# Setup laid out anew in a graph kernel: x and h in pieces of 112 and 13 rows, padding and zeroing stores moved

## The chip, the cores and the metric

One core of one Trainium2 chip runs the whole program. The metric is device time in microseconds of one launch. Time before: 7617.77 us, the median of 3 runs (7603.9 to 7624.69).

## The reference

12,500 nodes with 128 features, 412,500 edges sorted by their end `dst`, 32 attributes and a weight for each edge. Two layers, each added to its input and normalised:

```python
# layer 0 (continuous filter)
h = x @ w_in + b_in                                   # [N, 64]
Wij = (ssp(f_ij @ w_f1 + b_f1) @ w_f2 + b_f2) * weight[:, None]
agg = segment_sum(h[idx_j] * Wij, idx_i, N)           # idx_i = pairlist[0] = src
x = layernorm(x + ssp(agg @ w_o1 + b_o1) @ w_o2 + b_o2)
# layer 1 (graph convolution with degree norm, batch norm, relu)
msg = (x @ W)[src] * (dinv[src] * dinv[dst])[:, None]
out = segment_sum(msg, dst, N) + b
x = layernorm(x + relu(batchnorm(out)))
```

## The kernel before, in words

The program has five stages with a barrier of all engines between them: setup, filter layer, node update, graph layer, norm and store. The change touches the first two. The order of the work on each engine is written out by hand; engines wait for one another through semaphores, and DMAs are issued from the queues of SyncE, ScalarE and GpSimd.

**Setup** (`setup_stages`). SyncE loads the indices src and dst (L356 to L361) and then x (L363) as 125 rows of 51,200 bytes, one DMA: node n lies in row n // 100. ScalarE issues the weights' loads and then four stores of zeros (L393 to L397) that set the padding rows (N to NT) of h_tab, h_parts, y_tab and y_parts. VectorE casts the indices, TensorE turns them (L503), VectorE copies them out (L584) and makes digits of them (L618 to L636). Then a loop over 25 batches (`staged`, NB = 25, each 4 x 125 nodes): ScalarE copies a batch of x (L406), TensorE turns it (L534), ScalarE copies it out (L420), TensorE multiplies with w_in after a bias product (L541, L543), ScalarE copies h out of PSUM (L425, L426), GpSimd and ScalarE split h into three bf16 parts (L468, L415, L471), and ScalarE issues the two stores of 125 rows (L430, L431). Two buffers of h alternate: the copy at L425 waits for the stores issued in the stage before, of the batch two earlier. In the same loop TensorE counts, after each second batch, how many edges fall into each of 98 buckets of 128 src nodes (L526, 34 products each time, HN = 12 times), from one-hot digits that VectorE makes (L653, L655) beside row digits (L675 to L681) and twin marks (L666, L668). GpSimd issues in the loop, after each split, four stores of zeros (L474) to the message table: it has 98 buckets of 4,608 rows, of which the last 768 (the hole) are zeroed, and of the last bucket all. At the end of the loop VectorE and TensorE fold the counts (L556, L558) and VectorE sets a flag (L746 to L749) which says whether the fast path of the later stages may run. Its limits are checked there: no bucket has over 4,608 rows, and none under 3,840.

**Filter** (`filter_stages`, the path with `_windows`). 403 groups of 1,024 edges. SyncE loads the attributes, dst rows, weights and a window of h for each group (L889, L898, L893, L903). TensorE, ScalarE and VectorE work out the messages and each message's row in its bucket (its rank among the edges seen so far), and GpSimd scatters eight times 128 rows per group (L1476). The row buffer of a group is used again two groups later: ScalarE's copy at L1211 waits for the scatters of that group to have landed. Before the first group VectorE makes a table (L1286), and GpSimd sets the row of degrees, 12,672 numbers on one partition, to zero (L1466) and waits for the zeros of setup. After the groups the buckets are summed.

## Time and profile before

| | us |
|---|---|
| profiled execution | 7612.12 |
| its span | 7610.5 |
| runs: median (lowest, highest) | 7617.77 (7603.9, 7624.69) |
| GpSimd busy | 5119.1 (67%) |
| TensorE busy | 5845.9 (77%) |
| VectorE busy | 5166.7 (68%) |
| ScalarE busy | 3583.1 (47%) |

In the profile PE is TensorE, PEld its weight loads, DVE VectorE, ACT ScalarE, POOL GpSimd and SP SyncE; SPq and ACTq are the issues of DMAs from those queues. L12 is line 12 of the kernel. The profile's slices show setup in the first 3.5% of the span and the filter until about 60%. Its list of DMA issues gives x as one DMA of 6250 KB, the stores of zeros from GpSimd as 103 of 291 KB each, the stores of a batch of h as 125 KB and 187.5 KB, and the stores of the result as 250 KB. The DMA engines are one to two tenths busy in the filter's slices.

### The profile page before, as it was taken

Reading aid. Unit: us, or ns where it says so; the run is one execution under the profiler, and the core shown is the slowest. Engines: PE = TensorE matmul, PEld = TensorE weight load, DVE = VectorE, ACT = ScalarE, POOL = GpSimd, SP = SyncE. Lnnn points to the kernel's source line nnn. Section 1 sums busy time; section 2 is a strip of 40 time slices with the busy share of each in tenths; the row PEclk is TensorE's granted clock in tenths of the full one; section 3 lists DMA queues with packets and bytes.
Section 4 is the critical chain, followed back from the end, with each engine's and each line's share of the span. In section 5 each row is a group of like instructions: output and inputs, shape, how many; then the busy total and the mean of one; then the engine's idle time right before and its main releaser. Section 6 shows DMA issues by size and latency. Waiting matters only on the chain. (4 is left out here: it accounts for less than half of the span.)

```text
span 7610.5 us, 149352 instructions
## 1 busy us (share of the span) xinstructions
PE 5845.9 (77%) x41792; PEld 4217.8 (55%) x41792; DVE 5166.7 (68%) x13199; ACT 3583.1 (47%) x5657; POOL 5119.1 (67%) x5275
## 2 busy tenths in 40 slices
PE   5677776777777777777787657766899999999994
PEld 4455555555555555555555546654566666666662
DVE  6577777777777777777777755545777777777774
ACT  1455555555555555555555530025333333333334
POOL 4577777777777777777777762223677777777770
PEclk5677777676566577776556768987999999999995
DMA  5311112121111112111211129953422222222222
GB/s 196 112 56 55 56 56 57 56 56 56 55 56 56 55 56 56 57 55 55 56 55 56 56 95 345 360 214 124 112 77 77 76 77 77 76 77 77 77 76 74
DMA packets 434860, 679.54 MB, mean 89 GB/s; under 512 B 221377, under 2 KB 321649, under 8 KB 421329
## 3 DMA queue, kind: packets, MB, share of 16 engines
q0 software_dynamic: 188976, 349.98, 15.4%
q1 hardware_dynamic: 233152, 305.98, 12.7%
q10 hardware_dynamic: 12496, 21.46, 0.8%
q14 instruction: 215, 1.76, 0.1%
q8 instruction: 21, 0.34, 0.0%
HBM read 441.52 MB, written 235.50 MB: 89 GB/s over the span
## 5 line engine op out<-in xcount | busy, mean ns | idle before, releaser
L1476 POOL DMA_INDIRECT msg_tab<-big x3224 | 3192.3, 990 | 1061.5 <-issue 1038.2
L2009 POOL DMA_INDIRECT big<-y_parts,big x1616 | 1579.3, 977 | 551.3 <-issue 489.0
L2090 ACT CAST big<-ps 128x980 bf16<-128x980 f32 x804 | 784.8, 976 | 1265.6 <-PE ps L2038 1265.6
L2050 PE MATMUL ps<-big 128*128 128x384 bf16 x6566 | 1196.0, 325 | 0.0
L2142 DVE TENSOR_SCALAR big<-big,dstF 128x343 bf16<-128x343 f16 (+2 forms) x3216 | 973.0, 334 | 228.2 <-PE ps L2038 224.4
L1314 DVE TENSOR_TENSOR big<-big 128x512 f32<-128x512 f32 x403 | 279.2, 693 | 1166.1 <-ACT big L1211 1166.0
L1211 ACT CAST big<-big 128x512 bf16<-128x512 f32 x403 | 249.2, 618 | 1628.1 <-DMA msg_tab<-big 1627.9
L1032 PE MATMUL ps<-big 128*128 128x128 f32 x3224 | 758.4, 409 | 303.1 <-ACT big L1206 303.1
L1032 PEld LDWEIGHTS ps<-big 128*128 128x128 f32 x3224 | 642.6, 296 | 565.8 <-ACT big L1206 565.8
L2050 PEld LDWEIGHTS ps<-big 128*128 128x128 bf16 x6566 | 580.4, 97 | 347.9 <-issue 0.9
L1024 PE MATMUL ps<-big 2*128 2x512 bf16 x806 | 308.1, 470 | 561.4 <-ACT big L1195 561.4
L1051 PE MATMUL ps<-big 128*128 128x128 f32 x3224 | 671.5, 373 | 0.0
L1051 PEld LDWEIGHTS ps<-big 128*128 128x128 f32 x3224 | 574.3, 268 | 146.1 <-issue 146.1
L1310 DVE TENSOR_REDUCE big<-big 128x8 f32<-128x784 f32 x403 | 637.9, 1583 | 13.8
L1042 PEld LDWEIGHTS ps<-big 128*128 128x128 bf16 x9672 | 600.2, 134 | 5.7
L1042 PE MATMUL ps<-big 128*128 128x64 bf16 x9672 | 581.7, 239 | 0.0
L1093 PE MATMUL ps<-arena,big 128*128 128x192 bf16 x3528 | 351.9, 264 | 190.8 <-DVE big L1363 190.7
L2141 DVE TENSOR_SCALAR big<-big,srcF 128x128 bf16<-128x128 f16 x1608 | 419.7, 261 | 84.0 <-PE ps L2038 77.1
L1093 PEld LDWEIGHTS ps<-arena,big 128*128 128x128 bf16 x3528 | 335.5, 145 | 207.3 <-issue 159.8
L1199 ACT ACTIVATE big<-big 128x1024 bf16<-128x1024 bf16 x403 | 425.8, 1057 | 45.7
L1195 ACT ACTIVATE big<-ps,big 128x1024 bf16<-128x1024 f32 x403 | 441.6, 1096 | 0.0
L1024 PEld LDWEIGHTS ps<-big 2*128 2x128 bf16 x806 | 46.3, 97 | 685.7 <-ACT big L1195 685.2
(277 smaller groups left out, 10436.1 us busy)
## 6 DMA issues: line engine op xcount, KB each, us to landing
arena<-msg_tab SPq DMA_DIRECT2D x98, 1746.0 KB, 8.7
big<-in_edge_attr SPq DMA_DIRECT2D x403, 128.0 KB
msg_tab<-big POOLq DMA_INDIRECT x3224
msg_tab<-big POOLq DMA_DIRECT2D x103, 291.0 KB
big<-y_parts,big POOLq DMA_INDIRECT x1616
big<-h_parts SPq DMA_DIRECT2D x403, 48.0 KB
big<-y_parts SPq DMA_DIRECT2D x2, 4704.0 KB, 32.0
y_parts<-big SPq DMA_DIRECT2D x25, 375.0 KB
```

The costliest lines, as they stand in the source:

```text
L1032: mm = pe.matmul(ps_hid[:, P * q:P * q + P], m.w1_s[:, q % 2, :], attrT[:, P * (q // 2):P * (q // 2) + P], start=True, stop=True)
L1042: mm = pe.matmul(ps_row[:, F * j:F * j + F], pick[s][:, P * j:P * j + P], hwin[s][:, F * n:F * n + F], start=(n == 0), stop=(n == 2))
L1051: mm = pe.matmul(ps_filt[:, P * q:P * q + P], hid[s][:, P * q:P * q + P], m.w2_s[:, :], start=False, stop=(q == J // 2 - 1), skip_group_ch ...
L1093: mm = pe.matmul(ps_bucket[t], node_hot[t][:, :, r], bucket[t][:, r, 0:3 * F], start=(r == 0), stop=(r == BT - 1))
L1195: nc.scalar.activation(far, ps_dst, ACT.Abs, bias=m.negwin[:, bass.ds(g, 1)]).then_inc(far_done, 1)
L1199: nc.scalar.activation(pick[s], far, ACT.Relu, bias=1.0, scale=-1.0, accum_out=count[s]).then_inc(pick_done, 1)
L1310: nc.vector.tensor_reduce(rank[s], prod.rearrange("p h j -> p j h"), AX.X, ALU.add).then_inc(rank_done, 1)
L1476: nc.gpsimd.indirect_dma_start(out=m.msg_tab[:, :], out_offset=bass.IndirectOffsetOnAxis(ap=sidx[s][:, j:j + 1], axis=0), in_=row[s][:, j, ...
L2009: nc.gpsimd.indirect_dma_start(out=m.grow[s][:, 3 * D * j:3 * D * j + 3 * D], out_offset=None, in_=m.y_parts[:, :], in_offset=bass.Indirec ...
L2050: mm = pe.matmul(ps_rows, m.cnt[h][:, a, :], m.y_part[:, HALF * h + a, :], start=(h == 0 and a == 0), stop=(h == 1 and a == HALF - 1))
L2090: nc.scalar.copy(m.cnt[h][:, :, SLOTS * i:SLOTS * i + SLOTS].rearrange("p h (a w) -> p h a w", a=2), ps_cnt[i % 2][:, :, 0:SIDE * HALF].re ...
L2142: last = nc.vector.tensor_scalar(hot_cols(i, t), m.iota_half[:, 0:width_m[t]], 512.0 * h, m.dstF[:, bass.ds(at, 1)], ALU.add, ALU.is_equal)
```

## The change

x is loaded, and each batch of h stored, as rows 0 to 111 and rows 112 to 124, so two DMAs for each one. The four padding stores go from ScalarE's queue to GpSimd's, right after the constants. GpSimd also issues there the zeroing of the last bucket (6 stores), and none in the loop. The holes of the other 97 buckets are zeroed during the filter, from SyncE's queue: one before the loop over groups, then one for each of the next 96 groups; GpSimd waits for all of them before group 192. So that no message of the first 192 groups can fall in a hole, the setup counts twice: once when 6 of the counting steps are done (no bucket over 3,840 rows by then), and once at the end. Counting goes in 13 steps of 32 groups instead of 12 of 34; the 13th comes after the loop. The row of degrees is set to zero by a DMA from SyncE instead of GpSimd's memset.

```diff
-HG = 34
-HN = 12
+LAST = FULL // HOLE + 1
+PUT = (4 + LAST) // 2
+EARLY = 6
+WIDE = 112
+HG = 32
+HN = 13
@@ setup, SyncE
-            sp.dma_start(m.xs_flat[:, :], io["x"].rearrange("(p c) d -> p (c d)", p=NP)).then_inc(s_x, 16)
+            for a, z in ((0, WIDE), (WIDE, NP)):
+                sp.dma_start(m.xs_flat[a:z, :], io["x"].rearrange("(p c) d -> p (c d)", p=NP)[a:z, :]).then_inc(s_x, 16)
@@ setup, ScalarE
-            act.dma_start(m.h_tab[N:NT, :].rearrange("(p r) d -> p (r d)", r=2), m.zeros[0:(NT - N) // 2, 0:2 * F]).then_inc(s_hpad, 16)
...
-                    act.wait_ge(s_hst[s], 32 * turn + 32)
+                    act.wait_ge(s_hst[s], 64 * turn + 64)
...
-                    act.dma_start(h_rows[:, bass.ds(q * (B * F), B * F)], hb[s]).then_inc(s_hst[s], 16)
-                    act.dma_start(hp_rows[:, bass.ds(q * (B * 3 * F), B * 3 * F)],
-                                  hp[s].rearrange("p t n f -> p (t n f)")).then_inc(s_hst[s], 16)
+                    for a, z in ((0, WIDE), (WIDE, NP)):
+                        act.dma_start(h_rows[a:z, bass.ds(q * (B * F), B * F)], hb[s][a:z, :]).then_inc(s_hst[s], 16)
+                        act.dma_start(hp_rows[a:z, bass.ds(q * (B * 3 * F), B * 3 * F)],
+                                      hp[s].rearrange("p t n f -> p (t n f)")[a:z, :]).then_inc(s_hst[s], 16)
@@ setup, GpSimd
-            pool.wait_ge(s_x, 16)
+            for n, (table, width) in enumerate(((m.h_tab, 2 * F), (m.h_parts, 3 * F), (m.y_tab, 2 * D), (m.y_parts, 3 * D))):
+                source = m.zeros[0:(NT - N) // 2, 0:width]
+                pool.dma_start(table[N:NT, :].rearrange("(p r) d -> p (r d)", r=2),
+                               source.bitcast(BF16) if n % 2 else source).then_inc(m.scattered[n % 2], 16)
+            for t in range(LAST):
+                pool.dma_start(hole_rows(m, (NBK - 1) * BROWS + t * HOLE), hole_zeros(m)).then_inc(m.scattered[t % 2], 16)
+            pool.wait_ge(s_x, 32)
...
                     split(2 * i + s, s)
-                    for t in range(4):
-                        zero_rows(i * (8 * BROWS) + (4 * s + t) * BROWS + FULL, t % 2)
             split(NB - 1, (NB - 1) % 2)
-            for b in range(8 * (NB // 2), NBK):
-                zero_rows(b * BROWS + FULL, b % 2)
-            for t in range(FULL // HOLE):
-                zero_rows((NBK - 1) * BROWS + t * HOLE, t % 2)
+            for s in range(2):
+                pool.wait_ge(m.scattered[s], 16 * PUT)
@@ setup, TensorE and VectorE
             staged(pe, NB, stage)
-            pe.wait_ge(s_fold, 4)
+            count_digits(HN - 1)
+            pe.wait_ge(s_fold, 2)
+            pe.wait_ge(s_count, 4)
...
+            def count_buckets(t):
+                nc.vector.tensor_tensor(diag, psB.rearrange("p (b j) -> p b j", b=HB),
+                                        own[0:HA * J, :].unsqueeze(1).to_broadcast([HA * J, HB, J]), ALU.mult).then_inc(s_count, 1)
+                dve.wait_ge(s_count, 2 * t + 1)
+                nc.vector.tensor_reduce(per_b[:, HB * t:HB * t + HB], diag, AX.X, ALU.add).then_inc(s_count, 1)
...
+                if k == EARLY:
+                    dve.wait_ge(s_own, 7)
+                    count_buckets(0)
+                    dve.wait_ge(s_count, 2)
...
+            nc.vector.tensor_scalar(broken[:, 2 * HB:3 * HB], cnt[:, 0:HB], float(FULL), None, ALU.is_gt).then_inc(s_broken, 1)
@@ filter, SyncE
+            def zero_hole(b):
+                sp.dma_start(hole_rows(m, b * BROWS + FULL), hole_zeros(m)).then_inc(holes_put, 16)
+
             load_edges(0, 0)
             load_edges(1, 1)
             load_window(0, 0)
-            with sp.Fori(0, (G - 3) // 2) as i:
+            sp.dma_start(degrow.rearrange("o (n c) -> o n c", c=ZERO_COLS),
+                         m.zeros[0:1, :].unsqueeze(1).to_broadcast([1, NT // ZERO_COLS, ZERO_COLS])).then_inc(deg_zeroed, 16)
+            zero_hole(NBK - 2)
+            with sp.Fori(0, NBK // 2 - 1) as i:
                 for s in range(2):
...
+                    turn(2 * i + s + 2, s)
+                    zero_hole(2 * i + s)
+            with sp.Fori(NBK // 2 - 1, (G - 3) // 2) as i:
+                for s in range(2):
+                    turn(2 * i + s + 2, s)
@@ filter, VectorE and GpSimd
             dve.wait_ge(tables_put, 4)
+            dve.wait_ge(deg_zeroed, 16)
...
-            nc.gpsimd.memset(degrow, 0.0).then_inc(deg_added, 1)
-            for s in range(2):
-                pool.wait_ge(scattered[s], 16 * HOLES[s])
-            pool.sem_inc(pool_turn, 1)
...
-            over(pool, G, scatter)
+            with pool.Fori(0, EARLY * HG // 2) as i:
+                for s in range(2):
+                    scatter(2 * i + s, s, i)
+            pool.wait_ge(holes_put, 16 * (NBK - 1))
+            with pool.Fori(EARLY * HG // 2, G // 2) as i:
+                for s in range(2):
+                    scatter(2 * i + s, s, i)
+            scatter(G - 1, (G - 1) % 2, G // 2)
```

`turn` holds the loads of one group as before.

## Rows read from the trace of the kernel before

**Rows 1.** The page's costliest group: line, engine, shapes, count, busy us, mean ns, idle before it
```profile
L1476 POOL DMA_INDIRECT msg_tab<-big x3224 | 3192.3, 990 | 1061.5 <-issue 1038.2
```

**Rows 2.** Timeline of the filter near 3000 us: start, us, engine, line, operation, idle before
```profile
3007.20 0.16 DVE L1326 TENSOR_TENSOR big<-big 128x8 uint32<-128x8 f32 x1
...
3012.21 0.96 POOL L1476 DMA_INDIRECT msg_tab<-big  x1 [0.30 <-issue]
```

**Rows 3.** Timeline of the filter's start
```profile
269.52 0.34 SPq L889 DMA_DIRECT2D big<-in_edge_attr  x1
...
269.83 10.65 POOL L1466 MEMSET arena<- 1x12672 f32 x1 [16.09 <-issue]
...
270.01 10.89 DVE L1286 CAST big<-big 128x784 bf16<-128x784 f32 x1 [19.35 <-issue]
...
281.16 0.69 PE L1018 MATMUL ps<-ident,big 128*128 128x128 f32 x2 [9.73 <-DVE big L1289]
...
303.70 1.03 POOL L1476 DMA_INDIRECT msg_tab<-big  x1 [23.23 <-DVE big L1326]
```

**Rows 4.** Windows: length, busy us by engine (count), TensorE clock, DMA share, GB/s
```profile
4.00:17.00 13.00, 1.95 (x8) 1.57 (x8) 3.61 (x8) 0.00 (x0) 0.00 (x0) 1.00 0.87 291
...
26.00:62.00 36.00, 10.12 (x49) 7.83 (x48) 33.57 (x70) 0.00 (x0) 0.00 (x0) 0.60 0.31 133
...
256.00:262.00 6.00, 0.00 (x0) 0.00 (x0) 0.00 (x0) 0.00 (x0) 0.00 (x0) 0.50 0.59 217
262.00:268.50 6.50, 0.00 (x0) 0.00 (x0) 0.00 (x0) 0.00 (x0) 0.00 (x0) 0.50 0.01 3
...
5055.00:5061.50 6.50, 0.00 (x0) 0.00 (x0) 0.00 (x0) 0.00 (x0) 0.00 (x0) 0.50 0.00 0
```

**Rows 5.** Timeline of the setup until the first transpose of x
```profile
16.99 2.29 DVE L575 CAST big<-arena 128x4096 f32<-128x4096 int32 x1 [3.44 <-DMA arena<-in_dst]
...
48.33 0.60 PE L519 MATMUL ps<-big 1*104 1x64 f32 x2
...
59.40 1.19 DVE L655 TENSOR_SCALAR arena<-big 128x272 bf16<-128x272 bf16 x8
...
67.39 1.93 PE L534 MATMUL ps<-ident,big 125*128 125x125 f32 x8 [18.46 <-ACT big L406]
```

**Rows 6.** Timeline of the setup's last batches and its end
```profile
238.51 1.94 PE L543 MATMUL ps<-big 128*125 128x64 f32 x8
...
241.25 0.37 ACT L425 COPY big<-ps 125x256 f32<-125x256 f32 x1 [3.94 <-DMA h_parts<-big]
...
241.31 0.28 ACTq L430 DMA_DIRECT2D h_tab<-big  x1
...
241.61 0.41 ACTq L431 DMA_DIRECT2D h_parts<-arena  x1
...
242.02 0.14 DVE L743 TENSOR_SCALAR big<-ps 1x1 f32<-1x1 f32 x1 [0.28 <-PE ps L558]
...
246.58 0.37 ACT L425 COPY big<-ps 125x256 f32<-125x256 f32 x1 [3.23 <-DMA h_parts<-arena]
...
249.95 0.49 DVE L746 TENSOR_SCALAR big<-big 128x512 f32<-128x512 f32 x1 [7.78 <-POOL arena L471]
```

**Rows 7.** Timeline of the setup: the first two counts of digits
```profile
75.97 3.12 PE L526 MATMUL ps<-arena 128*104 128x64 bf16 x34
...
86.63 3.12 PE L526 MATMUL ps<-arena 128*104 128x64 bf16 x34
```

**Rows 8.** Groups of the first 400 us, columns as in the page
```profile
L474 POOL DMA_DIRECT2D msg_tab<-big x103 | 67.1, 654 | 2.3
...
L653 DVE TENSOR_SCALAR arena<-big 128x272 bf16<-128x272 bf16 x156 | 25.5, 236 | 73.0 <-PE ps L526 73.0
```

**Rows 9.** Chain that ended last: start, us, what (one of many alike)
```profile
7540.32 3.99 DMA out<-big
```

**Rows 10.** Windows of the setup, columns as in rows 4
```profile
70.00:80.00 10.00, 10.00 (x63) 8.32 (x61) 0.87 (x3) 3.81 (x10) 5.28 (x9) 0.50 0.34 110
```

More of the change, by code:

```diff
@@ L252, in zero_table, with hole_rows, hole_zeros @@
                       zeros[:, :].unsqueeze(1).to_broadcast([P, n, ZERO_COLS])).then_inc(done, 16)
+def hole_rows(m, at):
+    return m.msg_tab[bass.ds(at, HOLE), :].rearrange("(p r) d -> p (r d)", p=P)
+def hole_zeros(m):
+    return m.zeros[:, 0:HOLE // P * MROW // 2].bitcast(BF16)
 def setup(nc, m, io):
@@ L296, in setup_stages @@
     diag = work[0:HA * J, 5676:5676 + HB * J].rearrange("p (b j) -> p b j", b=HB)
-    per_b = work[0:HA * J, 5740:5740 + HB]
-    cnt = work[0:HA, 5748:5748 + HB]
-    broken = work[0:HA, 5756:5756 + 2 * HB]
+    per_b = work[0:HA * J, 5776:5776 + 2 * HB]
+    cnt = work[0:HA, 5740:5740 + 2 * HB]
+    broken = work[0:HA, 5800:5800 + 3 * HB]
     worst = work[0:HA, 5772:5773]
@@ L304, in setup_stages @@
     psB = ps[0:HA * J, 4, 0:HB * J]
-    psN = ps[0:HA, 5, 0:HB]
+    psN = ps[0:HA, 5, 0:2 * HB]
     psV = ps[0:1, 5, 64:65]
@@ L391, in _ @@
                 act.dma_start(m.gbb[:, t:t + 1], v.rearrange("(p o) -> p o", o=1)).then_inc(s_w, 16)
-            act.dma_start(m.h_tab[N:NT, :].rearrange("(p r) d -> p (r d)", r=2), m.zeros[0:(NT - N) // 2, 0:2 * F]).then_inc(s_hpad, 16)
-            act.dma_start(m.h_parts[N:NT, :].rearrange("(p r) d -> p (r d)", r=2),
-                          m.zeros[0:(NT - N) // 2, 0:3 * F].bitcast(BF16)).then_inc(s_hpad, 16)
-            act.dma_start(m.y_tab[N:NT, :].rearrange("(p r) d -> p (r d)", r=2), m.zeros[0:(NT - N) // 2, 0:2 * D]).then_inc(s_hpad, 16)
-            act.dma_start(m.y_parts[N:NT, :].rearrange("(p r) d -> p (r d)", r=2),
-                          m.zeros[0:(NT - N) // 2, 0:3 * D].bitcast(BF16)).then_inc(s_hpad, 16)
             act.sem_inc(s_xTc, 2)
             act.sem_inc(s_hb, 4)
-            act.sem_inc(s_hst[0], 32)
-            act.sem_inc(s_hst[1], 32)
+            act.sem_inc(s_hst[0], 64)
+            act.sem_inc(s_hst[1], 64)
             def take_x(q, s):
@@ L471, in split @@
                 nc.gpsimd.tensor_tensor(hp[s][:, :, 2, :], h_rest, hp[s][:, :, 1, :], ALU.subtract).then_inc(s_split, 1)
-            def zero_rows(at, s):
-                pool.dma_start(m.msg_tab[bass.ds(at, HOLE), :].rearrange("(p r) d -> p (r d)", p=P),
-                               m.zeros[:, 0:HOLE // P * MROW // 2].bitcast(BF16)).then_inc(m.scattered[s], 16)
             with pool.Fori(0, NB // 2) as i:
@@ L726, in _ @@
             dve.wait_ge(s_hist, HN)
-            nc.vector.tensor_tensor(diag, psB.rearrange("p (b j) -> p b j", b=HB),
-                                    own[0:HA * J, :].unsqueeze(1).to_broadcast([HA * J, HB, J]), ALU.mult).then_inc(s_fold, 1)
-            dve.wait_ge(s_fold, 3)
-            nc.vector.tensor_reduce(per_b, diag, AX.X, ALU.add).then_inc(s_fold, 1)
+            count_buckets(1)
             dve.wait_ge(s_folded, 1)
@@ L733, in _ @@
             dve.wait_ge(s_broken, 1)
-            nc.vector.tensor_tensor(cnt[:, 1:2], cnt[:, 1:2], extra, ALU.subtract).then_inc(s_broken, 1)
+            nc.vector.tensor_tensor(cnt[:, HB + 1:HB + 2], cnt[:, HB + 1:HB + 2], extra, ALU.subtract).then_inc(s_broken, 1)
             dve.wait_ge(s_broken, 2)
-            nc.vector.tensor_scalar(broken[:, 0:HB], cnt, float(BROWS), None, ALU.is_gt).then_inc(s_broken, 1)
-            nc.vector.tensor_scalar(broken[:, HB:2 * HB], cnt, float(FULL), None, ALU.is_lt).then_inc(s_broken, 1)
-            dve.wait_ge(s_broken, 4)
+            nc.vector.tensor_scalar(broken[:, 0:HB], cnt[:, HB:2 * HB], float(BROWS), None, ALU.is_gt).then_inc(s_broken, 1)
+            nc.vector.tensor_scalar(broken[:, HB:2 * HB], cnt[:, HB:2 * HB], float(FULL), None, ALU.is_lt).then_inc(s_broken, 1)
+            nc.vector.tensor_scalar(broken[:, 2 * HB:3 * HB], cnt[:, 0:HB], float(FULL), None, ALU.is_gt).then_inc(s_broken, 1)
+            dve.wait_ge(s_broken, 5)
             nc.vector.tensor_scalar(broken[:, HB + 1:2 * HB], broken[:, HB + 1:2 * HB], inner, None, ALU.mult).then_inc(s_broken, 1)
-            dve.wait_ge(s_broken, 5)
-            nc.vector.tensor_reduce(worst, broken, AX.X, ALU.max).then_inc(s_broken, 2)
+            dve.wait_ge(s_broken, 6)
+            nc.vector.tensor_reduce(worst, broken, AX.X, ALU.max).then_inc(s_broken, 1)
             dve.wait_ge(s_folded, 2)
@@ L903, in load_window, with turn @@
                 sp.dma_start(hwin[s], m.h_parts[bass.ds(base, P), :]).then_inc(window_in[s], 16)
+            def turn(k, s):
+                before = k - 1
+                sp.wait_ge(dst_out, before)
+                load_edges(k, s)
+                sp.wait_ge(msg_done, before)
+                sp.sem_inc(window_turn, 1)
+                load_window(before, 1 - s)
+            def zero_hole(b):
+                sp.dma_start(hole_rows(m, b * BROWS + FULL), hole_zeros(m)).then_inc(holes_put, 16)
             load_edges(0, 0)
@@ L1465, in pool_windows @@
             pool.sem_inc(agg_done, 3)
-            nc.gpsimd.memset(degrow, 0.0).then_inc(deg_added, 1)
-            for s in range(2):
-                pool.wait_ge(scattered[s], 16 * HOLES[s])
-            pool.sem_inc(pool_turn, 1)
             def scatter(g, s, turn):
```

29 lines of the change are left out of this document (11 added, 18 removed).

## The prediction

> **What bounds the kernel now.** I read the page first, then the setup (0 to 270 us), where most of the diff lies, by windows, groups and timeline.
>
> The filter stage, from 304 to about 4,560 us, belongs to GpSimd. Its row scatter runs 3,224 times at 990 ns, and nearly all its idle time beside that is its own issue gap [rows 1]. The group of eight that starts at 3012.21 had its row numbers ready at 3007.36 (3007.20 + 0.16), so GpSimd is never short of data there [rows 2]. Whatever makes the first scatter (303.70 us, [rows 3]) start earlier moves the whole rest forward by as much.
>
> The setup is a chain of three limits. (a) The load of x, in 125 rows: from 26 to 62 us the DMA engines are 0.31 busy at 133 GB/s, while the index loads before it had 0.87 and 291 GB/s [rows 4]. TensorE had finished the index work at 48.93 and turned the first x at 67.39, 18.5 us later [rows 5]. (b) The 25 batches of h. In each, ScalarE copies h out of PSUM, issues two stores, and the copy one batch later waits for them: copy at 241.25, stores issued until 242.02, next copy at 246.58, released by a DMA: 4.6 us of landing in a cycle of 5.3 [rows 6]. That is one of the shortest. From the first count at 75.97 to the last product's end at 240.45 the 12 pairs of batches took 164.5 us, 13.7 us a pair or 6.85 a batch [rows 6, 7], so a mean landing of about 6. Where the stores did not hold it, TensorE made a pair in 10.66 us (75.97 to 86.63, [rows 7]). What lengthens the landings are 103 stores of zeros, 291 KB each, from GpSimd's queue [rows 8] (the page lists their size). (c) The way into the filter. VectorE's last but two setup op starts at 249.95 and takes 0.49, DMA goes on at 0.59 until about 262, then nothing moves for 6.5 us, and SyncE issues its first filter load at 269.52 [rows 3, 4, 6]. At the filter's end the same silent stretch (5055 to 5061.5) is as long [rows 4], so I read (c) as: wait until the last DMA of setup has landed, plus 6.9 us. Then VectorE's first cast takes 10.89 us beside a 10.65 us GpSimd memset on one partition; both end within 0.5 us, and TensorE starts at 281.16 [rows 3].
>
> **The change part by part.** All on the profiled execution's own times (span 7610.5, execution 7612.1).
>
> *x in 112 and 13 rows.* Nothing is added but one SyncE issue. In the trace x moved 6.4 MB at 133 GB/s in 48 us; at the 291 GB/s of the 128-row loads [rows 4] it takes 22 us. With 3.2 MB of indices and 1.8 MB of zeros before it at the same rate it has landed at 4 + 39 = 43 us, even so ahead of TensorE's 48.93. TensorE is late next, not x. This also holds if the 13 rows are slow.
>
> That 112 rows spread as 128 do is not in the trace. The Trainium skill, in DMA: Bandwidth & Descriptors (section on why a DMA increments its semaphore by 16), says that a transfer uses the largest number of engines up to 16 that divides its outer dimension, so 5 for 125 rows, 16 for 112 and 13 for 13. Five of 16 engines is 0.3125, and [rows 4] has 0.31, so the trace agrees for 125; for 112 and 13 no row does. By the rule the x load would run about as estimated above.
>
> *Padding rows leave ScalarE's queue; GpSimd issues them and six stores of zeros (1.8 MB) at once.* GpSimd has nothing else to do then. But these share engines with the index loads, which start VectorE's rigid chain (its cast of dst at 16.99, hot digits ready at 60.59, [rows 5]). Bounds: 0 if the index loads are served first; 2.1 MB at 291 GB/s = 7.2 us if all goes ahead of them. I take 5, since both flow together. Everything after shifts by it.
>
> *First batch.* TensorE ready at 48.93 + 5; from its first transpose to its first count it needed 75.97 - 67.39 = 8.6, so 62.5. The hot digits (32 columns instead of 34, 0.18 less) are ready at 60.59 - 0.18 + 5 = 65.4. So the first count starts at 65.5, against 75.97.
>
> *The loop over h.* The zero stores of GpSimd go (103 x 654 ns issue, 67 us, partly hidden in waits). TensorE's pair becomes 10.66 - 0.18 = 10.48. ScalarE's queue: two issues end 0.77 after the copy starts [rows 6], four I put at 1.7. Landing: the final stores of out, 250 KB in 125 rows with no other traffic, take 3.99 us [rows 9]; at 133 GB/s 1.9 of that is data, 2.1 fixed. At 291 GB/s the 320 KB of a batch are 1.1, so 3.2. Cycle 1.7 + 3.2 + 0.05 = 4.95 a batch, 9.9 a pair, under TensorE's 10.48. Bounds for the landing: 2.1 and today's mean of 6. I take 3.2; the loop is then TensorE's, and VectorE, which waited 73.0 us for counts in the 164.5 of the loop [rows 8], needs 91.5 / 12 = 7.6 a pair beside it. The mid-loop count of buckets, two ops of 0.22, hides there.
>
> Count 12 of 13 starts 11 pairs later, at 65.5 + 115.3 = 180.8. It lasts 2.94, the last product about 3.0: 186.7. The 13th count (2.94) follows; its digits are ready 3 us after the 12th count. Ends 189.8. VectorE's end chain: 0.7 for the two bucket ops with their waits, 1.7 from the last product's end at 240.45 (the folding matmul stood behind it) to the last small op's end at 242.16, 0.1 for the op added, 0.7 for the last three [rows 6]: 193.0. ScalarE's side is later: last product 186.7, copies and split 3.4 (246.58 to VectorE's release at 249.95), four issues 1.7, landing 3.2: 195.0. I add 3 for waits not seen: 198.0.
>
> *Into the filter.* No backlog: 198.0 + 6.9 = 204.9 for SyncE's first load, against 269.52: 64.6 saved.
>
> *Zero row of degrees by DMA instead of GpSimd's memset.* VectorE's cast ended 0.42 after the memset (280.90 and 280.48), so without it it costs between 0.4 and 10.9; I take 1, since so close an end looks like one waiting for the other. The two tables are ready 1.8 after the block starts, but the first edges land 0.7 + 2.1 to 3.3 after it, so TensorE starts at +3.5 instead of +11.64: 8.1 saved [rows 3], bounds 0 and 9.8. The DMA of zeros (50 KB) is issued at about +3.5 and awaited only by VectorE, whose first work comes 6.3 after TensorE's start; it hides, bound 3.
>
> *97 stores of zeros in SyncE's queue during the filter, and GpSimd's loop cut in two.* 0.35 issue each, behind it the edge loads of the next group, which are fetched about a group early. 0.3 MB at 291 GB/s is 1.0 us of DMA in a group of 10.5 whose engines the page's slices show one to two tenths busy. A scatter's landing may grow by 1; the slack is 12.21 - 7.36 = 4.9 [rows 2]. If the cover were gone: 97 us. I cost 0 and 1 us for loop starts. The wait of GpSimd for all 97 comes at group 192 while the last was issued at about group 97: 0; queued behind it would be every scatter.
>
> Sum: 64.6 + 8.1 - 1 = 72. Execution 7540; the median of the runs shown is 5.7 above the profiled execution, so on that footing 7545.
>
> **The rivals.**
> *TensorE's clock rises.* [Rows 10] has TensorE 10.00 of 10 us busy with the granted clock at 0.50 (1.2 GHz), in just this mixture of work, so I keep 0.50. If it rose to 2.4 GHz, the pair would be bound by VectorE (7.6) or the stores (9.9): 12 x 0.6 to 2.9, 7 to 35; nearer the stores I take 15, and 3 in the last count and products: 7527. Chance 0.08. The Trainium skill, in TensorE: Matmul & The Clock Gate (Part 1, The HAM clock gate), says sustained activity releases the throttle, and a denser loop would by that run faster; the row of a full 10 us at 0.50 speaks against it here.
>
> *The stores still set the loop.* With two more issues and a landing of 4.0 as in [rows 9] the cycle is 5.75 a batch, 0.51 over TensorE's: 24 x 0.51 = +12, 7557. With 4.6 as in [rows 6] it is 6.35: +27, 7572. With today's mean of 6 it is 7.75: +60, 7605. For: today's release is always a store's. Against: the zero stores are gone and rows are spread over more engines. This is also how the change could fail to do what it says, if 112 and 13 rows gain nothing. Chance 0.17.
>
> *The zeros slow the filter, and the kernel gets slower.* Place: SyncE's and GpSimd's DMAs in groups 1 to 97. Mechanism: a scatter lands late behind the zeros, ScalarE's copy into that row buffer waits, and GpSimd starves. It costs only from 4.9 us of extra landing on, and eats the gain of 72 at 4.9 + 72/97 = 5.6. With 6.4 extra: 97 x 1.5 = 145, so 7690. Against: 1 us of traffic per group. Chance 0.04.
>
> *Something undoes about 60 us elsewhere* (the index loads, the waits into the filter): about 7605, 0.03.
>
> **How the numbers follow.** Forecast 7545 with chance 0.68. The low end takes 0 for the index delay, no unseen waits and the clock: 7545 - 5 - 3 - 18 = 7519, say 7520; the high end takes the late stores at 4.6 and half of what lies beyond: 7585. About 0.3% (23 us) is what a measurement of this kernel can tell from no change. Faster by more: forecast, clock and most of the late stores (up to a landing of about 5.5), 0.90. Within: 0.06. Slower: 0.04.
>
> **What would show it.** x landed by about 43 us, TensorE's first transpose of x at about 54, first count at 65; pairs of counts 10.5 us apart, waits of ScalarE for h stores nearly gone; SyncE's first filter load near 205; first cast of the filter about 1 us; first scatter near 231; scatter cadence 10.5 us a group as before, in groups 1 to 97 too. Wrong if pairs take over 11.5 us, if the silent stretch before the filter ends later than 210, or if GpSimd has data waits before group 97.

## The result, and the profile after

The changed kernel takes 7594.6 us (median of 11 runs, 7586.8 to 7612.6) against 7614.0 (median of 11 on the same chip, 7594.6 to 7635.7): ratio 0.9976, 95% interval 0.9964 to 0.9987. So 18 us were gained by the ratio (19 by the medians) where some 72 were forecast, and the time lies outside the range. The profiled execution takes 7595.0 with a span of 7593.3. Of the runs further down, one of e17's six was slow throughout (7872 us at a granted clock of 0.63, the others 0.75), and its median and ratio leave that one out.

The setup gained what was forecast, and a little more. The timeline of the changed kernel from the first x to the first scatter (start, us, engine, line, operation, idle before):

```profile
52.23 1.14 ACT L412 COPY big<-big 125x512 f32<-125x512 f32 x2 [18.28 <-DMA big<-in_x]
...
54.30 1.90 PE L538 MATMUL ps<-ident,big 125*128 125x125 f32 x8 [0.71 <-DMA gbb<-in_beta]
...
65.62 2.98 PE L530 MATMUL ps<-arena 128*104 128x64 bf16 x32 [2.56 <-DVE arena L671]
76.14 2.95 PE L530 MATMUL ps<-arena 128*104 128x64 bf16 x32
...
181.00 2.95 PE L530 MATMUL ps<-arena 128*104 128x64 bf16 x32
187.10 2.98 PE L530 MATMUL ps<-arena 128*104 128x64 bf16 x32
...
191.41 0.39 ACTq L438 DMA_DIRECT2D h_parts<-arena  x1
...
195.01 0.56 DVE L738 TENSOR_REDUCE big<-big 1x1 f32<-1x402 f32 x1
...
196.43 0.21 PE L562 MATMUL ps<-big 104*13 104x16 f32 x2 [6.34 <-DVE big L658]
...
198.84 0.14 DVE L763 TENSOR_SCALAR flag_i<-big 1x1 int32<-1x1 f32 x1
...
200.88 0.34 SPq L903 DMA_DIRECT2D big<-in_edge_attr  x1
...
201.38 0.57 DVE L1311 CAST big<-big 128x784 bf16<-128x784 f32 x1 [2.39 <-issue]
...
203.04 0.66 PE L1043 MATMUL ps<-ident,big 128*128 128x128 f32 x2 [0.38 <-issue]
...
226.29 1.05 POOL L1499 DMA_INDIRECT msg_tab<-big  x1 [36.22 <-issue]
```

The first count stands at 65.62 (it was at 75.97, [rows 7]), pairs of counts are 10.5 us apart, the first filter load at 200.88 and the first scatter at 226.29 instead of 269.52 and 303.70 [rows 3]. So 77.4 us had been gained when the filter began. Two views say what bounds the loop now, the groups of the first 320 us and windows of it (length, busy us of PE, PEld, DVE, ACT, POOL, TensorE's clock, DMA share, GB/s):

```profile
L669 DVE TENSOR_SCALAR arena<-big 128x256 bf16<-128x256 bf16 x169 | 26.5, 232 | 23.8 <-PE ps L530 23.8
...
L431 ACT COPY big<-ps 125x256 f32<-125x256 f32 x25 | 9.3, 373 | 23.9 <-PE ps L547 22.8 <-DMA h_parts<-arena 0.9
```
```profile
70.00:80.00 10.00, 10.00 (x61) 8.16 (x59) 9.93 (x28) 3.88 (x10) 7.48 (x4) 0.50 0.25 87
...
170.00:180.00 10.00, 10.00 (x60) 8.06 (x59) 4.60 (x23) 3.94 (x12) 4.91 (x4) 0.50 0.21 62
```

ScalarE's copy of h waits for a store 0.9 us in 25 batches. TensorE is busy the whole window and its clock stays at 0.50, as in [rows 10].

What was gained there went in the filter. The page's rows of the scatters and of the graph layer's gather, after:

```profile
L1499 POOL DMA_INDIRECT msg_tab<-big x3224 | 3239.6, 1005 | 1076.8 <-issue 1076.8
L2039 POOL DMA_INDIRECT big<-y_parts,big x1616 | 1589.7, 984 | 550.9 <-issue 490.3
```

The scatter's mean was 990 ns [rows 1] and is 1005; the gather's was 977 and is 984. From the first to the last scatter it was 4229.6 us and is 4279.2. The same by line (duration of one: min/median/max ns, then first and last start), of the kernel before and of the changed one:

```profile
L1476 POOL DMA_INDIRECT msg_tab<-big x3224: 952/959/1817, 303.7 to 4533.3; - x190
```
```profile
L1499 POOL DMA_INDIRECT msg_tab<-big x3224: 962/967/1492, 226.3 to 4505.5; - x190
```

Two things grew. The median rose by 8 ns: 3224 x 8 = 26 us. And what single scatters take above the median, summed over all scatters (below: the excess), rose from 104 to 125 us: 21 us. With 2 us more of gaps that is the 49.6. The gather adds 10.4. So 77.4 - 49.6 - 10.4 = 17.4, against 17.1 between the two profiled executions.

Where the excess comes from can be seen in the timeline of the changed kernel's filter. Shown are the rows of GpSimd's scatters and of three of VectorE's operations:

```profile
2398.39 0.69 DVE L1341 TENSOR_TENSOR big<-big 128x512 f32<-128x512 f32 x1 [2.76 <-ACT big L1236]
...
2398.87 1.05 POOL L1499 DMA_INDIRECT msg_tab<-big  x1 [0.30 <-issue]
...
2401.49 0.97 POOL L1499 DMA_INDIRECT msg_tab<-big  x1 [0.30 <-issue]
...
2401.61 0.68 DVE L1348 TENSOR_TENSOR big<-big 128x512 bf16<-128x512 f32 x1
...
2402.29 0.68 DVE L1302 TENSOR_TENSOR big<-big 128x512 f32<-128x512 f32 x1
...
2402.76 1.05 POOL L1499 DMA_INDIRECT msg_tab<-big  x1 [0.30 <-issue]
...
2408.89 0.69 DVE L1341 TENSOR_TENSOR big<-big 128x512 f32<-128x512 f32 x1 [2.84 <-ACT big L1236]
...
2409.21 1.21 POOL L1499 DMA_INDIRECT msg_tab<-big  x1 [0.30 <-issue]
```

The scatter at 2409.21 starts while L1341 (msg minus its high part, both operands in SBUF) has 0.37 us to run, and is 0.24 longer than 0.97. The one at 2398.87 starts 0.21 before L1341's end, the one at 2402.76 0.21 before L1302's end: each 0.08 longer. The one at 2401.49 starts with VectorE in no such operation; L1348 begins 0.12 later, and neither is longer for it. Counted over the trace: 669 scatters start more than 0.12 us before the end of L1341, L1348 or L1302 (265, 129 and 275), and they hold 122 of the 125 us of excess (59.5, 40.7 and 21.7). Such a scatter is longer by what the operation still has to run, less 0.12 us; 96 to 100% of them keep to this within 20 ns. L1335, L1306 and L1324, as long but with an operand in PSUM, do nothing of the kind, and neither do the reductions L1331 and L1337, which read one SBUF tile.

### The profile page after: what moved, and what is told of

It is laid out like the page before. It is cut to its first block and busy times, and to the rows that moved or that the text cites. A ratio compares the mean times of both kernels' runs of the same rounds, so it can differ in the third digit from the quotient of the medians.

```text
span 7593.3 us, 149535 instructions
## 1 busy us (share of the span) xinstructions
PE 5875.8 (77%) x41800; PEld 4237.4 (56%) x41800; DVE 5172.3 (68%) x13223; ACT 3579.3 (47%) x5657; POOL 5129.2 (68%) x5181
## 5 line engine op out<-in xcount | busy, mean ns | idle before, releaser
L1499 POOL DMA_INDIRECT msg_tab<-big x3224 | 3239.6, 1005 | 1076.8 <-issue 1076.8
L1341 DVE TENSOR_TENSOR big<-big 128x512 f32<-128x512 f32 x403 | 279.2, 693 | 1211.3 <-ACT big L1236 1211.3
L1236 ACT CAST big<-big 128x512 bf16<-128x512 f32 x403 | 249.2, 618 | 1660.3 <-DMA msg_tab<-big 1660.1
L1057 PE MATMUL ps<-big 128*128 128x128 f32 x3224 | 763.1, 411 | 306.7 <-ACT big L1231 306.7
L1057 PEld LDWEIGHTS ps<-big 128*128 128x128 f32 x3224 | 648.5, 298 | 578.8 <-ACT big L1231 578.8
L1076 PE MATMUL ps<-big 128*128 128x128 f32 x3224 | 682.5, 377 | 0.0
L1076 PEld LDWEIGHTS ps<-big 128*128 128x128 f32 x3224 | 585.0, 272 | 149.5 <-issue 149.5
L1337 DVE TENSOR_REDUCE big<-big 128x8 f32<-128x784 f32 x403 | 638.0, 1583 | 13.7
L2054 PE MATMUL ps<-big 128*128 128x128 bf16 x4848 | 312.8, 222 | 150.7 <-DMA big<-y_parts,big 136.7
```

What stands on the lines that cost most here:

```text
L1057: mm = pe.matmul(ps_hid[:, P * q:P * q + P], m.w1_s[:, q % 2, :], attrT[:, P * (q // 2):P * (q // 2) + P], start=True, stop=True)
L1076: mm = pe.matmul(ps_filt[:, P * q:P * q + P], hid[s][:, P * q:P * q + P], m.w2_s[:, :], start=False, stop=(q == J // 2 - 1), skip_group_ch ...
L1337: nc.vector.tensor_reduce(rank[s], prod.rearrange("p h j -> p j h"), AX.X, ALU.add).then_inc(rank_done, 1)
L1499: nc.gpsimd.indirect_dma_start(out=m.msg_tab[:, :], out_offset=bass.IndirectOffsetOnAxis(ap=sidx[s][:, j:j + 1], axis=0), in_=row[s][:, j, ...
```

## The experiments

All the filter figures together; the length is last minus first start of the scatters, excess as above:

```
kernel                          median mean  excess first   length   time of
                                 ns    ns    us     scatter us       its runs
before                           959   990   104    303.7   4229.6   7614.0
after                            967  1005   125    226.3   4279.2   7594.6
e1  before again                 962   987    88    304.9   4217.9   7599.5 (1)
e2  after, padding on ScalarE    967  1002   116    226.2   4269.0   7588.7
e3  before, loop cut             962   989    93    302.0   4222.3   7603.1 (1)
e4  before, padding on GpSimd    967   989    74    307.6   4221.6   7614.2 (1)
e5  before, zeros by SyncE       967  1005   124    247.1   4278.6   7623.0
e6  before, 112 + 13             958  1001   139    260.6   4268.0   7605.9 (1)
e7  before, degree row by DMA    958  1001   140    305.6   4267.4   7656.0 (1)
e8  after, zeros by GpSimd       967  1005   126    257.2   4278.4   7630.3 (1)
e9  after, msg+relu in PSUM      967   975    30    229.4   4178.8   7495.1
e10 before, msg+relu in PSUM     958   966    30    307.3   4149.2   7534.1
e11 after, relu in PSUM          967  1009   137    225.8   4295.1   7601.1 (1)
e12 after, late transfers        958   998   132    224.3   4258.4   7558.7 (1)
e13 e9 + e12, other order        962   977    54    227.8   4433.1   7743.1
e14 e12 again                    958   997   130    225.6   4254.3   7556.4
e15 after again                  971  1001    98    228.5   4261.9   7575.4 (1)
e16 e6 again                     962  1005   142    265.3   4278.0   7630.8 (1)
e17 e9 + e12                     958   968    36    223.9   4154.7   7458.4
```

(1) is a single run. The kernel before, measured beside them, was at 7607.2 (e1 to e4), 7624.6 (e5 to e8), 7635.7 (e9 to e12), 7602.1 (e13 to e16) and 7616.1 (e17). It moves by 34 us from one comparison to the next, so times of different comparisons are set side by side through the ratio to it, or through the lengths in the traces.

**e1, e2, e3, e4: is it the padding stores, or the cut loop?** e1 is the kernel before. e2 puts the four padding stores of the changed kernel back on ScalarE; e4 gives them to GpSimd in the kernel before:

```diff
-            act.dma_start(m.h_tab[N:NT, :]...).then_inc(s_hpad, 16)       (4 of them)
+            pool.dma_start(table[N:NT, :]...).then_inc(m.scattered[n % 2], 16)
```

e3 is the kernel before with GpSimd's loop cut at group 192:

```diff
-            over(pool, G, scatter)
+            with pool.Fori(0, 96) as i: ...
+            with pool.Fori(96, G // 2) as i: ...
```

> The kernel before, unchanged, profiled once more. It tells how far the cost of one scatter on GpSimd moves from one execution to the next. In the two traces so far its median is 959 ns before and 967 ns after, the mean 990 and 1005, and the first and last scatter lie 4,230 us apart before and 4,280 after. If the 8 ns belong to the kernels, this run shows 959 and a filter of 4,230 again. If they belong to the day or the chip, it shows any value between, 967 among them.

> The changed kernel with one part undone: the four padding stores of 86 rows are issued from ScalarE's queue again, after its weights; GpSimd issues only the six 128-row stores of zeros. Theory R (the four stores of 86 rows leave GpSimd's own descriptor queue in a state in which each later DMA from it costs more): the scatter's median falls from 967 to 959 ns, the mean from 1005 to 990, and the kernel gets 40 to 60 us faster than the changed one, so about 7545. Theory L (the loop over the scatters is cut in two, its instructions lie elsewhere): 967 and 1005 stay, about 7595. Theory D (the DMA traffic moved into the filter): also as changed.

> The kernel before with one part of the change alone: GpSimd's loop over the scatters cut in two at group 192, without a wait between. Theory L: the scatter's median rises from 959 to 967, filter 50 us longer, about 7660. Theory R and theory D: 959, about 7614.

> The kernel before with one part of the change alone: the four padding stores of 86 rows are issued by GpSimd at its start instead of by ScalarE; the 103 stores of zeros stay in its loop. Theory R: the scatter's median rises from 959 to 967, filter 50 us longer, about 7660 less what ScalarE's queue gains. Theory L and theory D: 959, about 7614.

e1 doesn't bring 959 back but 962, with an excess of 88: that much moves between two executions of one kernel. e2 keeps both losses (967 ns, 116 us), so taking back the padding stores alone gives nothing back; its ratio is 0.997 (0.995 to 0.999). e3 stays with the kernel before, so the cut loop isn't the cause. e4 showed that the two losses are separate, and fits none of the three theories: its median rose to 967, but its excess fell to 74, and the filter is no longer than before.

**e5 to e8: one part of the change alone, or one undone.** e5 moves the zeros of the buckets to SyncE in the filter; e6 loads x and stores h in 112 and 13 rows; e7 zeroes the degree row by DMA; e8 gives the zeros back to GpSimd in the changed setup:

```diff
e5 -                    zero_rows(i * (8 * BROWS) + (4 * s + t) * BROWS + FULL, t % 2)
   +                    zero_hole(2 * i + s)                                  (SyncE)
e6 +            for a, z in ((0, WIDE), (WIDE, NP)): ...
e7 -            nc.gpsimd.memset(degrow, 0.0).then_inc(deg_added, 1)
   +            sp.dma_start(degrow..., m.zeros[0:1, :]...).then_inc(deg_zeroed, 16)
e8 -                    zero_hole(2 * i + s)
   +                    zero_rows(i * (8 * BROWS) + (4 * s + t) * BROWS + FULL, t % 2)
```

> The kernel before with one part of the change alone: the 97 stores of zeros go during the filter from SyncE's queue, GpSimd issues only the last bucket's six at its start, and its loop is cut at group 192 with the wait. x and h stay in 125 rows, padding on ScalarE. Theory Z (this part costs the filter its 50 us, in all groups): mean of a scatter about 1003 ns instead of 990, 4,270 us from first to last scatter instead of 4,218 to 4,230; the setup gains from the missing traffic, first scatter about 265 to 280. Theory S (something of setup's new layout, pieces or counting, costs it): mean 988, 4,225, and the whole kernel 25 to 40 us faster than before.

> The kernel before with one part of the change alone: x and h in pieces of 112 and 13 rows. Theory Z: scatter as before (mean 988, 4,225 us). Theory S: mean 1003. In both x lands near 40 us instead of 66; the loop over h gains only where the landing gets shorter in spite of the zero stores: first scatter 265 to 290.

> The kernel before with one part of the change alone: the row of degrees is set to zero by a DMA from SyncE, not by GpSimd's memset. The first cast of the filter should take about 0.6 us instead of 10.9 and the first scatter start 8 us earlier, near 296. Theories Z and S: scatter as before, mean 988, so 8 us in all. If the missing memset is what changes GpSimd's pace, mean 1003.

> The changed kernel with one part undone: the zeros of 97 buckets are stored by GpSimd in setup's loop again, the other parts stay, and GpSimd waits for them before its first scatter. Theory Z: scatter as before the change, mean 989, 4,220 to 4,230 us. Theory S: mean 1003, 4,275. The setup shows what the zero stores cost once x and h are in pieces: if the landing of h stays short, the loop stays near 10.5 us a pair and the first scatter near 235; if the traffic lengthens it again, 260 or more.

To the first scatter e5 gains 57 us and e6 43 of the 77, and e8 loses 31. All four have the long filter, 4267 to 4279 us, though e6, e7 and e8 write no zeros in it. So the traffic of the zeros isn't what lengthens it. Theory Z fails on e6, e7 and e8, theory S on e5 and e7: no one part is the cause, and e6 and e7 lengthen the filter though their parts touch no scatter. e5's time is that of the kernel before (ratio 0.999, 0.9976 to 1.0004): 57 us won, 49 lost. Sorted by median, the runs split by one feature: in after, e2, e4, e5 and e8 (all 967) GpSimd starts its setup with transfers (four in e4, six in e2 and e5, ten in after and e8), and in before, e1, e3, e6 and e7 (958 to 962) it doesn't.

In e7 VectorE's first cast indeed falls from 10.89 us [rows 3] to 0.57, and from the first filter load to the first scatter it is 25.4 us, against 34.2 before:

```profile
280.20 0.34 SPq L889 DMA_DIRECT2D big<-in_edge_attr  x1
...
280.70 0.57 DVE L1288 CAST big<-big 128x784 bf16<-128x784 f32 x1 [17.43 <-issue]
...
305.60 1.03 POOL L1479 DMA_INDIRECT msg_tab<-big  x1 [39.26 <-DVE big L1330]
```

That its setup ended 10.7 us later (280.20 against 269.52), in code that was not changed, is not explained, and its single time of 7656.0 is the longest but one here.

**e9, e10, e11: no operation with two SBUF operands.** msg and relu move to PSUM. This needs the degree row beside the attributes in one bank, with a wait for it, and the degree addition ahead of the one-hots. e10 is the same on the kernel before, e11 has relu alone:

```diff
-    relu = work[:, 2512:3024]
+    relu = ps[:, 1, :]
-    msg = work[:, 7664:8176]
+    msg = ps[:, 0, :]
-    ps_deg = ps[0:1, 0, 0:P]
+    ps_deg = ps[0:1, 5, 2 * P:3 * P]
...
+                if not (isinstance(g, int) and g == 0):
+                    pe.wait_ge(deg_added, g)
...
-                pe.wait_ge(ln_made, free(g))
+                pe.wait_ge(hid_done, free(g))
```

> The changed kernel with the filter's message tile (msg) and the hidden part relu kept in PSUM instead of SBUF (the degree row's bank moves beside the attributes' bank, with one wait of TensorE and VectorE's degree addition ahead of the one-hots). So none of VectorE's long additions and subtractions of the filter (rest L1341, low L1348, hidden add L1302) reads two SBUF tiles any more. Theory P (port): a scatter whose start falls within one of those three VectorE operations ends as much later as that operation still has to run; in the trace of the changed kernel 98% of the excess over the median (122 of 124.6 us) belongs to such scatters (rest 59, low 41, hidden add 22 us). P expects the excess over the median to fall from 124.6 us to under 15, the mean scatter from 1005 ns to about 970, the filter's scatters from 4279 us to 4155 to 4175 us, the kernel to about 7475 us. Theory Z (traffic of the early transfers or something else beside VectorE): the filter stays at 4265 to 4285 us, the kernel at 7590 to 7600. A new wait of VectorE or ScalarE in place of GpSimd's as the bound would show as idle gaps between scatters above 0.322 us.

> The kernel before with the same two tiles in PSUM. P expects its filter at 958 + 322 ns a scatter, 4125 to 4145 us from first to last scatter (4229.6 before), the kernel at about 7520 us, so that between this kernel and the changed one in the same form the gain of the setup (77 us to the first scatter) comes through but for the 8 to 9 ns by which the median scatter is longer there (some 27 us) and the gather's 10 us: a difference of about 40 us in favour of the change instead of 19. Theory Z expects no change against the kernel before (7600 to 7620).

> The changed kernel with relu alone in PSUM: only the hidden add L1302 stops reading two SBUF tiles. P expects no scatter stretched by the hidden add any more (22 us of the excess in the changed kernel), rest and low still do it; how often depends on the phase they then stand in, so the excess is 70 to 140 us with the hidden add's part at zero. Z expects 4265 to 4285 us as before.

e9 runs at 0.983 (0.979 to 0.987) of the kernel before, e10 at 0.988 (0.984 to 0.992). The timeline of e9, where L1343, L1350 and L1304 are what L1341, L1348 and L1302 were:

```profile
2396.79 0.70 DVE L1343 TENSOR_TENSOR ps<-ps,big 128x512 f32<-128x512 f32 x1 [2.15 <-ACT big L1238]
...
2397.33 0.96 POOL L1502 DMA_INDIRECT msg_tab<-big  x1 [0.30 <-issue]
...
2410.31 0.68 DVE L1350 TENSOR_TENSOR big<-ps,big 128x512 bf16<-128x512 f32 x1
...
2410.78 0.97 POOL L1502 DMA_INDIRECT msg_tab<-big  x1 [0.30 <-issue]
```

The overlap is nearly as before (558 scatters of e9 start more than 0.12 us before the end of one of the three, against 669), the operations are as long, but no scatter is longer. So it is the operands, not the meeting; and it is what they read, since L1350 and L1304 still write to SBUF. Of e9's remaining 29.8 us of excess, 28.2 stand with the scatters that start in the one-hot comparison L1329, the fourth operation with both inputs in SBUF. e9's scatters take 4 us more than the range expected for them, e10's too (4149.2), and the times are 20 and 14 us over (7475 and 7520 expected); this excess is 15 us above the bound set for e9, the rest is not followed up. e11 keeps the excess of L1341 and L1348 and loses the hidden add's; those two then met the scatters more often (134 us), so that nothing was won.

Between e10 and e9, measured in one comparison, lie 39 us, where 40 were expected: with the meetings gone, the change brings twice what it brought, and the 8 to 9 ns are what is still missing.

**e12, e14: GpSimd's ten transfers behind its loop of batches.**

```diff
             pool.wait_ge(s_const, 1)
-            for n, (table, width) in enumerate(...): pool.dma_start(...)
-            for t in range(LAST): pool.dma_start(hole_rows(...), hole_zeros(m))...
...
             split(NB - 1, (NB - 1) % 2)
+            (the same ten here)
```

> The changed kernel with GpSimd's ten transfers of zeros (four padding stores, six of the last bucket) issued after its loop over the 25 batches instead of at its start. In all kernels where GpSimd starts with transfers (the changed one, e2, e4, e5, e8) the median scatter is 967 ns, in the others (before, e1, e3, e6, e7) 958 to 962. Theory B (the early transfers raise every later scatter of the run): median back to 958 to 962, filter 20 to 30 us shorter unless the phase against VectorE makes up for it. Theory B0 (it is which queue carries the zeros, or where the tile lies, not the time): median stays 967.

> e12 again with rounds enough for an interval (one time of 7558.7 there). B expects 27 us from the filter and 10 us from the gather against the changed kernel: 7550 to 7570, ratio to the kernel before near 0.992 to 0.994. If the single time was chance it is 7585 to 7600.

The rows by line of e12 and of e14:

```profile
L1499 POOL DMA_INDIRECT msg_tab<-big x3224: 952/958/1488, 224.3 to 4482.7; - x190
```
```profile
L1499 POOL DMA_INDIRECT msg_tab<-big x3224: 952/958/2129, 225.6 to 4479.9; - x190
```

The median is back at 958, the gather at 976 and 975, and the start of the filter no later. The kernel is at 7556.4, ratio 0.9944 (0.9929 to 0.996; 0.992 to 0.994 expected), against 0.9976 for the changed kernel in its own comparison. From trace to trace (after to e14) the scatters give back 25 us, with 6 us more of excess, and the gather 14. The ratios alone give back 24 us (0.32%). The same ten transfers, of the same queue and in the same order, cost each later scatter 8 to 9 ns when they stand at the start. Why, no run shows.

**e15, e16: does the meeting belong to the kernel or to the execution?**

> The changed kernel unchanged, profiled once more. Open: whether the part of the filter's length that hangs on the phase between VectorE and the scatters (104 and 88 us of excess in two executions of the kernel before, 125 in the changed one) belongs to the kernel or to the execution. If to the kernel: excess 115 to 130, filter 4270 to 4285 us. If to the execution: anywhere from 75 to 140. The median of 967 ns comes back in both cases.

> e6 again (kernel before with x and h in pieces of 112 and 13 rows). There the excess was 139 us though the median scatter was 958 ns. If the phase belongs to the kernel: 130 to 145 again and a filter of 4260 to 4275 us. If to the execution: 75 to 110 is as likely, as in the two executions of the kernel before.

Both in part. The changed kernel had 125 and then 98 us of excess, the kernel before 104 and 88, e6 139 and then, as e16, 142. So the 21 us between the first two traces are no more than what two executions of one kernel can differ by; e6, e7, e12, e14 and e16 (130 to 142) stand apart from both executions of the kernel before. The median of e15 is 971 and e16's is 962, so the levels are 958 to 962 and 967 to 971. All 19 profiles keep to them: the eight in which GpSimd starts with transfers have the higher one, the eleven others the lower.

**e13, e17: both at once.** e13 has e9's tiles and e12's late transfers, with the one-hot comparison back ahead of the degree addition:

```diff
-                if before:
-                    degrees(before[0])
                 if here:
                     rank_hots(here[0])
                 if before:
+                    degrees(before[0])
                     rest(*before[:2])
```

> The changed kernel with msg and relu in PSUM (as e9), GpSimd's ten transfers of zeros behind its loop of batches (as e12), and the one-hot comparison back ahead of the degree addition, as in the changed kernel. In e9 28.2 of the 29.8 us of excess stood with scatters that started within that comparison (VectorE, both operands in SBUF), the eighth of a group. Theory P expects it gone as it ends 0.27 us earlier (excess under 10 us), theory B a median of 958 ns: 3224 scatters at 958 to 962 + 321 ns, 4125 to 4140 us from first to last; with the gather's 10 us the kernel at 7425 to 7450 us. If the comparison then meets the seventh scatter instead, up to 30 us of excess stay and the kernel is at 7450 to 7470.

It is slower than the kernel before, 7743.1 (ratio 1.0185, 1.0171 to 1.0199), and its excess is 54 us, all of it still at the comparison. The groups of e13 and of e9 from 2000 to 2400 us:

```profile
L1337 DVE TENSOR_TENSOR big<-big,ps 128x784 f32<-128x784 bf16 x36 | 35.0, 971 | 59.4 <-PE ps L1084 59.4
L1045 PE MATMUL ps<-ident,big 128*128 128x128 f32 x74 | 22.5, 401 | 111.4 <-DVE arena L1361 111.4
L1233 ACT COPY big<-ps 128x256 f32<-128x256 f32 x37 | 13.8, 372 | 101.7 <-PE ps L1045 101.7
```
```profile
L1045 PE MATMUL ps<-ident,big 128*128 128x128 f32 x76 | 23.2, 403 | 90.1 <-DVE arena L1361 90.1
L1233 ACT COPY big<-ps 128x256 f32<-128x256 f32 x39 | 14.5, 372 | 62.0 <-PE ps L1045 62.0
```

The degree row shares a PSUM bank with the turned attributes, so TensorE (L1045) waits for VectorE's degree addition (L1361), now behind the comparison and the 0.97 us reduction that follows it. ScalarE's copy of the attributes waits 2.7 us a group instead of 1.6, and VectorE's rank product, which waits under 0.1 in e9, 1.6. The group takes 11.0 us, and GpSimd no longer bounds it.

> e9's form of the filter (msg and relu in PSUM, the degree addition ahead of the one-hot comparison) with e12's late transfers. In e13 the degree addition behind the comparison made TensorE's turning of the attributes wait 3 to 4 us in each group for it, because it shares their PSUM bank, and the group took 11.0 us (397 ns between scatters instead of 321); with e9's order this wait is 2.4 us in a group and bounds nothing there. Theories P and B together expect e9 less 27 us in the filter and less 6 to 10 us in the gather: 3224 scatters at 958 to 962 ns and 25 to 30 us of excess at the comparison, 4145 to 4155 us from first to last, kernel 7455 to 7470 us.

```profile
L1502 POOL DMA_INDIRECT msg_tab<-big x3224 | 3121.7, 968 | 1066.5 <-issue 1012.3
```

e17 has e9's order. It takes 7458.4 us, ratio 0.979 (0.9767 to 0.9814), the fastest here and 2.1% under the kernel before. The two causes add up: it is 37 us below e9, which was measured in another comparison (29 us by the ratios), where 33 to 37 were expected. Beside e10, the kernel before without the long meetings, the change with its transfers late brings 78 us in the profiled executions (7532.4 and 7454.3) and 65 by the ratios, about the 72 of the forecast. Without the two causes next to nothing of the miss is left.

## Why the prediction was wrong

*Failed: that a filter whose first scatter comes earlier moves forward by as much* ("Whatever makes the first scatter start earlier moves the whole rest forward by as much", and "scatter cadence 10.5 us a group as before"). The bound was read rightly. In the changed kernel every wait of the scatters is still "issue". But I took the 990 ns of [rows 1] as a property of the instruction. It is a floor of 959 ns (its median) and, in one scatter of five, what VectorE still has to run. Both parts were larger in the changed kernel, and the cadence of a group was 10.62 us and not 10.5.

The floor: *"GpSimd has nothing else to do then"* priced the ten transfers at the start by their traffic (5 us). They cost 26 us in the scatters and 10 in the gather; e12 and e14 show that this is theirs by moving them. It is two thirds of the 54 us that are missing. With them late (e14) the kernel takes 7556.4, in a comparison in which the kernel before took 7602.1: a gain of 43 us by the ratio, 7571 beside a kernel before of 7614, within the range and 26 from the forecast. Nothing in the trace of before could give this price. It was nearest to the rival of 0.03, "something undoes about 60 us elsewhere", which named no such place.

The meetings: +21 us in the first two traces, +26 from before to e14. L1341 waits for ScalarE's cast of the message (L1236), and that one waits for the scatters from its row buffer to land, so where VectorE's three operations meet the scatters depends on both; the phase between them differs from kernel to kernel. e9 and e10 show that the mechanism is real: with msg and relu in PSUM the filter is 100 and 80 us shorter. That its rise belongs to the change is not shown: executions of one kernel differ by up to 27 us, as much as the rise, and what sets the phase was not tried.

The Trainium skill, in SBUF — State Buffer (section "Who interferes with whom"), says that a VectorE instruction with two SBUF inputs contends with a GpSimd instruction that reads SBUF. It calls the port pair that the two share an exclusive lock, and says that the order of issue decides who blocks. The timelines agree for GpSimd behind VectorE (0.24 and 0.08 us above), if a scatter counts as such a reader. They show nothing of it for VectorE behind GpSimd: L1341 takes 692 ns on average where it starts within a scatter and 694 elsewhere. The prediction weighed this for no step, because no edit touches VectorE's work in the filter; but the edits move its phase.

*Right: the setup's loop.* The index delay is 4.7 us (forecast 5), the first count at 65.62 (65.5), a pair 10.5 (10.48), the twelfth count at 181.00 (180.8). The cast is 0.57 us (1), and from the first filter load to the first scatter it is 25.4 us (26.1).

*Right in part by luck: the way into the filter.* The first filter load stands at 200.88 (204.9), but two steps were wrong in opposite directions. VectorE's end chain was to end at 193.0 and ends at 198.98 (L763 above): its small operations up to L739 run from 189.52 to 195.77, behind the 13th count's digits, and the last matmuls wait for them (6.34 us at 196.43). And the silent stretch of 6.9 us did not come as I had read it, a fixed time behind the last store: the DMA engines carry nothing from 193 to 196 us, and SyncE's first load comes 1.9 us after VectorE's last operation. ScalarE's last store, issued at 191.41, was not what ended the setup.

*Wrong in size, without effect: x.* It landed at 52.2 instead of 43. TensorE's first transpose came at 54.3 as forecast, since the index work was ready no earlier. Windows of that time, columns as above:

```profile
30.00:42.00 12.00, 7.54 (x38) 5.53 (x37) 10.07 (x12) 1.28 (x1) 0.00 (x0) 0.58 1.07 264
42.00:52.00 10.00, 1.66 (x8) 1.66 (x8) 9.69 (x20) 0.00 (x0) 0.00 (x0) 0.50 0.50 56
```

With 112 rows the load keeps all the engines busy (share 1.07 at 264 GB/s, where 125 rows had 0.31 and 133 [rows 4]). What the forecast left out is the slow tail from 42 us on.

*Right: TensorE's clock.* It stayed at 0.50 (1.2 GHz) with 10.00 of 10 us busy in each window from 70 to 180 us; that rival didn't come. Nor did the late stores: 0.9 us of waits.

*Right: the 97 zeros in the filter, costed at 0.* Groups 1 to 97 take 10.64 us and the later ones 10.62, 2 us in all; in e14 and e15 it is 8 and 10, but in e8, which writes no zeros there, it is 5 as well, and in e9 and e17 it is -5 and -7. So no cost of these transfers shows.

*A slip in the range.* "Half of what lies beyond" 7572, towards 7605, gives 7588 and not 7585; the measured time lies outside either.

## What to carry to other kernels

A mean duration from a profile is not a constant. Where one instruction sets the pace some thousand times, look at its minimum, median and excess, find which operation of which engine the long ones start in, and price a change by what it does to that meeting. Where GpSimd issues the transfers that bound a loop, give VectorE's long two-operand work one operand in PSUM, but look at who else then shares the bank: one order of two operations made 285 us of difference between e13 and e17.

## What the runs showed of the hardware

A GpSimd scatter that starts in a VectorE `tensor_tensor` with both operands in SBUF is longer by the rest of that operation less 0.12 us (up to about 0.5; 669 scatters of the changed kernel). With one operand in PSUM it is not, in the 558 meetings of e9 with fp32 operands and in the 133 of the changed kernel with L1335, whose SBUF operand is bf16; L1329, with two bf16 operands in SBUF, lengthens scatters as the fp32 ones do. VectorE's operations are not longer for a scatter. Beside GpSimd's memset of 10.65 us, though, VectorE's cast took 10.89 us [rows 3], and 0.57 in e7 and the changed kernel, where the memset is gone. And scatters and gathers of a whole run take 8 to 9 and 7 ns more where GpSimd starts its setup with four, six or ten transfers of zeros (8 profiles against 11).
